# Cross-attention block on eight cores: three products as three f32r passes each, the first key range in two pieces, and a new mask test, bias and instruction orders

## The chip, the cores and the metric

One Trainium2 chip; the same program runs on all 8 of its cores, each on its own 4 of the 32 batch rows, and the cores exchange nothing. The metric is device time in microseconds (us) of the slowest core; lower is better. Engines: PE is TensorE (PEld its weight loads), DVE is VectorE, ACT is ScalarE, POOL is GpSimd, SP issues the transfers.

## The reference

Per batch row, with x of 56 x 256 and a context of 1500 keys x 128:

```
m = ctx @ W_mem.T;  p = softmax(x @ m.T / 16);  c = p @ m            # layer 0, over 1500 keys
g = sigmoid([x, c] @ W_gate.T + b);  x = rmsnorm(x + g * c) * w
q = layernorm(x) @ Wq / 8;  k, v = ctx @ Wkv                        # layer 1, 16 heads of 64
x = x + tanh(a) * (softmax(where(mask, q @ k.T, lowest)) @ v) @ Wo
x = x + tanh(f) * gelu(layernorm(x) @ W1) @ W2
```

Everything is float32. The mask is true for the last up to 375 keys of a row only, so attention of layer 1 needs just those 375 keys; a general path serves any other mask, and a test on the chip chooses between them.

## The kernel before

The code is written by hand for each engine, in one program with semaphores; each engine runs its list in order, and nothing is scheduled by a compiler. The four batch rows are handled as two halves of two rows (h = 0, 1), so that a tile of 2 x 64 padded tokens fills 128 partitions.

**Opening stage.** SP issues all loads (L242), in the order weights for the queries, mask, keys in three ranges of 500 for half 0 (`ctxT`), natural-order keys (`nat`), gate weights, and so on. PE first runs products on a constant (L1132, L1137), then layer 0's scores (`scores0`, L1174), transposes of keys (`context_T`, L1162) and probabilities (L1181), sums of context (`contexts0`, L1202), gate products, then layer 1's queries (L1253) and their product with Wk (`absorb`, L1267). ACT does the exponentials (`exp0`, L423) and copies (L412, L399 `context_hi`, L408 `values_hi`, L483 `queries_in`); DVE does maxima (L724), copies and the joining of the three ranges (`sums0`, L751, then L764 and L767); `any_attended` (L701) and `find_general` make the mask test.

**Attention of layer 1.** 28 tiles of 128 query rows by 375 keys. For each: scores (`score_tile`, L1281 to L1283), mask and row minimum on DVE (`masked`, L844), exponential on ACT (`exp_tile`, L493), reciprocal and `normalise` on DVE (L850, L855), transposes on PE (`probs_T`, L1294), a copy rounded to f32r on ACT (`probs_hi`, L502), the rest of the rounding on DVE (`probs_lo`, L861), and per group of two or three tiles `attend` (L1309 to L1311). Scores and `attend` are already "three f32r passes": with each operand split into hi (rounded to f32r) and lo (what was lost), hi*hi + hi*lo + lo*hi replaces one float32 product. The operands of `attend` are split on ACT (`values_hi`, L408) and POOL (`values_lo`, L317); for keys `context_hi` (L399) and `context_lo` (L309).

**Last stage.** `values` (L1325) multiplies by Wv, ACT copies the result (`values_in`, L513), `attention_out` (L1333) multiplies by Wo, `residual` and `hat2` (L868 to L878) do the layernorm with a step on POOL (L341), `rows2` (L1238) transposes it, `hidden` (L1349) multiplies by W1, ACT applies Gelu (`hidden_in`, L525), `feed_forward_out` (L1366) multiplies by W2, and `results` (L890, L896) adds and hands over to the output transfers (L286, L290). `attention_out`, `hidden` and `feed_forward_out` are float32 products. Half 1's last product is made in two halves of 128 columns, so that the first half is stored while the second is computed.

The order on each engine is a list of calls at the end of each block; in `fast()` these lists interleave the 28 tiles with the other work.

## Time and profile before

| | before |
|---|---|
| median of 3 runs | 115.55 us (115.06 to 115.92) |
| span of the profiled execution, slowest core (core 2) | 113.3 us |
| spans of the eight cores | 112.2 to 113.3 us |
| PE / PEld busy | 107.4 us (95%) / 94.4 us (83%) |
| DVE / ACT / POOL busy | 70.1 (62%) / 60.3 (53%) / 18.6 us (16%) |
| granted PE clock | 0.994 to 1.000 |

For the profiled execution the profile gives its own time as the span, from the first to the last instruction; the time of a run has 2.25 us more around it (115.55 less 113.3), if that execution was a median one. Busy time of PE is that of pipelined products whose ends are modelled, so how fast PE goes is read from the distance between starts, or from the pieces of the chain of waits, not from the duration of one.

### The profile page before, as it was taken

The numbers are of one execution on the slowest core, as the hardware profiler recorded it, in microseconds if no ns is written. First come the engines' busy times: TensorE is split into PE (matmuls) and PEld (weight loads), VectorE is DVE, ScalarE is ACT, GpSimd is POOL, SyncE is SP. The second block draws the span as 40 slices with busy tenths as digits, with TensorE's granted clock in tenths as the row PEclk, the third lists the DMA queues.
The fourth block names the chain that finished last, engine by engine and source line by source line (L and its number), as shares of the span: only waits on it lengthen the run. The fifth ranks groups of instructions, "written<-read, shape, count | busy, mean of one in ns | idle before, by whom it ended". The sixth has DMA issues, their size and how long they took to land.

```text
span 113.3 us, 2386 instructions; the slowest of 8 cores (112.2 to 113.3 us)
## 1 busy us (share of the span) xinstructions
PE 107.4 (95%) x838; PEld 94.4 (83%) x838; DVE 70.1 (62%) x215; ACT 60.3 (53%) x154; POOL 18.6 (16%) x28
## 2 busy tenths in 40 slices
PE   6959999999999999999999999999999999999980
PEld 6945488536998889999989999899999888989980
DVE  0074857268059999999659869999995511510120
ACT  5001931325976568667767878589985236131100
POOL 4000000033999400170000004400000010100000
PEclk9999999999999999999999999999999999999999
DMA  3989999999611817300027000000000000000021
GB/s 97 245 283 278 317 336 306 304 363 336 250 43 12 312 52 231 145 0 0 0 52 324 0 0 3 0 6 0 0 3 0 6 0 0 0 3 0 3 78 32
DMA packets 3482, 12.52 MB, mean 111 GB/s; under 512 B 389, under 2 KB 906, under 8 KB 3082
## 3 DMA queue, kind: packets, MB, share of 16 engines
q1 hardware_dynamic: 3466, 12.32, 33.4%
q8 instruction: 8, 0.13, 0.5%
q14 instruction: 8, 0.07, 0.2%
HBM read 12.06 MB, written 0.26 MB: 109 GB/s over the span
## 4 chain that ended last, share of the span: by engine, by line
PE 89%; DMA 6%; SPq 1%; issue 1%; DVE 0%
PE ps L1294 9%; PE ps L1253 7%; PE ps L1333 6%; PE ps L1366 6%; PE ps L1349 6%; DMA ctxT<-in_ctxt 6%; PE ps L1281 5%; PE ps L1174 5%; PE ps L1202 5%; PE ps L1309 5%; PE ps L1311 4%; PE ps L1310 4%; PE ps L1283 4%; PE ps L1282 4%; PE ps L1267 4%; PE ps L1325 3%
## 5 line engine op out<-in xcount | busy, mean ns | idle before, releaser
L493 ACT ACTIVATE ctxT<-ctxT,cmin 128x375 f32<-128x375 f32 x28 | 17.0, 609 | 5.9 <-DVE cmin L844 5.8
L861 DVE TENSOR_TENSOR pT_lo<-ps,pT_hi 125x384 fp32r<-125x384 f32 x28 | 15.1, 549 | 3.1 <-ACT pT_hi L502 3.0
L844 DVE CUSTOM_DVE_ANT_0 ctxT<-ps,mbias 128x375 f32<-128x375 f32 x28 | 15.1, 540 | 1.2 <-issue 0.9
L502 ACT ACTIVATE pT_hi<-ps 125x384 fp32r<-125x384 f32 x28 | 13.3, 487 | 2.6 <-PE ps L1294 2.5
L1294 PE MATMUL ps<-ident,ctxT 128*125 128x128 f32 x84 | 13.2, 276 | 0.1
L855 DVE TENSOR_SCALAR ctxT<-ctxT,rsum 128x375 f32<-128x375 f32 x28 | 13.0, 466 | 0.3
L1294 PEld LDWEIGHTS ps<-ident,ctxT 128*125 128x125 f32 x84 | 11.9, 187 | 0.7 <-issue 0.3
L1309 PE MATMUL ps<-pT_hi,cn_hi 125*128 125x256 f32 (+1 forms) x36 | 11.6, 323 | 0.1
L1311 PE MATMUL ps<-pT_hi,cn_lo 125*128 125x256 f32 (+1 forms) x36 | 10.8, 300 | 0.0
L1310 PE MATMUL ps<-pT_lo,cn_hi 125*128 125x256 f32 (+1 forms) x36 | 10.8, 300 | 0.0
L1281 PE MATMUL ps<-cT_hi,q_hi 128*128 128x376 f32 x28 | 10.7, 382 | 0.0
L1283 PE MATMUL ps<-cT_hi,q_lo 128*128 128x376 f32 x28 | 9.3, 334 | 0.0
L1282 PE MATMUL ps<-cT_lo,q_hi 128*128 128x376 f32 x28 | 9.3, 333 | 0.0
L1333 PE MATMUL ps<-wo,vT 128*128 128x256 f32 x32 | 8.2, 382 | 0.0
L1349 PEld LDWEIGHTS ps<-ffT,wq 128*128 128x128 f32 x64 | 7.6, 192 | 0.4
L1253 PEld LDWEIGHTS ps<-lnT,wq 128*128 128x128 f32 x64 | 7.4, 192 | 0.6 <-issue 0.4
L1253 PE MATMUL ps<-lnT,wq 128*128 128x112 f32 x64 | 7.7, 276 | 0.1
L507 ACT ACTIVATE oT<-ps 128x256 f32<-128x256 f32 (+1 forms) x12 | 5.1, 421 | 5.1 <-PE ps L1311 5.0
L1349 PE MATMUL ps<-ffT,wq 128*128 128x112 f32 x64 | 7.7, 274 | 0.0
L1366 PE MATMUL ps<-ctxT,vT 128*128 128x128 f32 (+1 forms) x48 | 7.7, 311 | 0.0
L1174 PE MATMUL ps<-ctxT,q0T 128*64 128x500 f32 x24 | 6.1, 602 | 1.4 <-DMA ctxT<-in_ctxt 1.4
L1309 PEld LDWEIGHTS ps<-pT_hi,cn_hi 125*128 125x128 f32 x36 | 6.8, 189 | 0.4 <-issue 0.2
(127 smaller groups left out, 199.2 us busy)
## 6 DMA issues: line engine op xcount, KB each, us to landing
ctxT<-in_ctxt SPq DMA_DIRECT2D x6, 500.0 KB, 10.7
ctx<-in_ctx SPq DMA_DIRECT2D x2, 768.0 KB, 18.9
wq<-in_wq SPq DMA_DIRECT2D x2, 512.0 KB, 15.2
ctxT<-in_w SPq DMA_DIRECT2D x1, 1024.0 KB, 6.6
wo<-in_wo SPq DMA_DIRECT2D x1, 1024.0 KB, 5.8
wq<-in_w SPq DMA_DIRECT2D x1, 1024.0 KB, 6.1
ctx<-in_nat SPq DMA_DIRECT2D x1, 512.0 KB, 10.3
wkT<-in_wkt SPq DMA_DIRECT2D x1, 512.0 KB, 17.1
```

The lines of the kernel that those rows point to most:

```text
L493: nc.scalar.activation(v, v, ACT.Exp, bias=cmin[:, n:n + 1], scale=-1.0, accum_out=sums[:, n:n + 1]).then_inc(a_exp, 1)
L844: v.tensor_tensor_reduce(out=sc[:, n % RING, :], in0=ps[:, SB[n % 2], ODD:ODD + CH], in1=mbias[:, b, :], scale=-1.0, scalar=-NEG, op0=ALU. ...
L861: v.tensor_tensor(pT_lo[0:KP, u % 2, :, cols], transposed(n), pT_hi[0:KP, u % 2, :, cols].bitcast(fp32), ALU.subtract).then_inc(v_pT, 1)
L1253: ins = mm(ps[:, QB[h][k], i * T:(i + 1) * T], wq[:, k, t, i * 128:(i + 1) * 128], lnT[:, t, :], start=(t == 0), stop=(t == DT - 1))
L1281: mm(bank, q_hi[:, b, cols], cT_hi[:, b, :], start=True, stop=False)
L1294: ins = tr(ps[0:KP, TBANK + n % TB, t * 128:(t + 1) * 128], sc[:, n % RING, t * KP:(t + 1) * KP], ident[:, :])
L1309: mm(ps[:, OB, 0:w], cn_hi[0:KP, b, t, :], hi, start=(t == 0), stop=False)
L1310: mm(ps[:, OB, 0:w], cn_hi[0:KP, b, t, :], lo, start=False, stop=False)
L1311: ins = mm(ps[:, OB, 0:w], cn_lo[0:KP, b, t, :], hi, start=False, stop=(t == KT - 1))
L1333: ins = mm(ps[:, ATTB[h], 0:D], vT[:, h, j].rearrange("p j s -> p (j s)"), wo[:, j, :], start=(j == 0), stop=(j == HP - 1))
L1349: ins = mm(ps[:, W1B[h][k], i * T:(i + 1) * T], w1[:, t, f * 128:(f + 1) * 128], ffT[:, t, :], start=(t == 0), stop=(t == DT - 1))
L1366: ins = mm(ps[:, bank, cols], h1T[:, h, f].rearrange("p j s -> p (j s)"), w2[:, f, cols], start=(f == 0), stop=(f == FT - 1))
```

## The change

1. `attention_out` of half 1 and `feed_forward_out` of both halves are made in three f32r passes. For that Wo and W2 are split: ACT makes the hi parts (`output_hi`, `second_hi`, four pieces of 128x512 each), POOL the lo parts (`output_lo`, `second_lo`, four each, only after `values_lo(1)`), all during the attention. The left operands are split in the last stage: `values_in` of half 1 writes hi and DVE makes lo (`values_lo` of DVE); after each Gelu an ACT copy (`hidden_hi`) and a DVE subtraction (`hidden_lo`).
2. Half 1's last product has its full 256 columns again, one result instruction and one output transfer.
3. Half 0's first key range arrives in two transfers of 256 KB (250 keys of both rows each) with a semaphore each; `first_scores` and `context_T` work on a piece at a time.
4. The mask lies as 16 rows of 375, so that one reduction suffices; a small product with a constant `parts`, `not_equal` and a maximum give the branch. The gate's bias is added by a product over 128 rows (row 0 of ones, the rest zero) instead of one row.
5. The lists of PE, ACT, DVE and POOL are put in another order throughout.

```diff
--- before.py
+++ after.py
             load(pack1[:, :], xt_wmem, pack1_in)
-            load(mrow[:, :], mask, mrow_in)
-            load_ctxT(0, 0)
+            load(mrow[:, :], mask.rearrange("b (c n) -> (b c) n", c=NCH), mrow_in)
+            for p in range(2):
+                load(ctxT_flat[:, p * BANK0:(p + 1) * BANK0], ctxt_in[0, 0, :, p * BANK0:(p + 1) * BANK0], first_in[p])
             load_ctxT(0, 1)
             load_ctxT(0, 2)
             load_natural()
             load(pack2[:, :], gate_w, pack2_in)
             load(pack3[:, :], gate_x, pack3_in)
+            sp.wait_ge(p_step, 3)
             load(bgate[0:1, :], bias_row, bias_in)
...
             load(w1[:, :, :], w1_in_d, w1_in)
-            sp.wait_ge(v_out, 1)
-            sp.dma_start(out[0], yd[:, 0, :]).then_inc(out_st, 16)
-            for k in range(2):
-                cols = slice(k * D // 2, (k + 1) * D // 2)
-                sp.wait_ge(v_out, k + 2)
-                sp.dma_start(out[1, :, cols], yd[:, 1, cols]).then_inc(out_st, 16)
-            sp.wait_ge(out_st, 16 * 3)
+            for h in range(HALVES):
+                sp.wait_ge(v_out, h + 1)
+                sp.dma_start(out[h], yd[:, h, :]).then_inc(out_st, 16)
+            sp.wait_ge(out_st, 16 * HALVES)
...
+            g.memset(first[:, :], 0.0).then_inc(p_step, 1)
+            g.memset(bgate[:, :], 0.0).then_inc(p_step, 1)
+            pool.wait_ge(p_step, 2)
+            g.memset(first[0:1, :], 1.0).then_inc(p_const, 1)
...
+            def second_lo(k):
+                part = w2[:, 2 * k:2 * k + 2, :]
+                pool.wait_ge(a_w2hi, k + 1)
+                g.tensor_tensor(w2_lo[:, 2 * k:2 * k + 2, :], part, w2_hi[:, 2 * k:2 * k + 2, :].bitcast(fp32),
+                                ALU.subtract).then_inc(p_w2lo, 1)
...
+            def output_lo(k):
+                part = slice(2 * k, 2 * k + 2)
+                pool.wait_ge(p_cn, 2)
+                pool.wait_ge(a_wohi, k + 1)
+                g.tensor_tensor(wo_lo[:, part, :], wo[:, part, :], wo_hi[:, part, :].bitcast(fp32),
+                                ALU.subtract).then_inc(p_wolo, 1)
...
+            context_lo(0)
             stats(0)
             row_scale(0)
             mask_bias(0)
+            mask_bias(1)
+            mask_bias(2)
             norm_scale(0)
-            mask_bias(1)
-            context_lo(0)
+            values_lo(0)
             context_lo(1)
-            values_lo(0)
-            mask_bias(2)
             general = is_general(nc.gpsimd)
             with pool.If(general == 0):
                 stats(1)
@@ -378,13 +433,29 @@
                 row_scale(1)
                 values_lo(1)
                 norm_scale(1)
+                output_lo(0)
+                output_lo(1)
+                output_lo(2)
+                output_lo(3)
+                second_lo(0)
+                second_lo(1)
+                second_lo(2)
+                second_lo(3)
+                value_pads(pe_s, TILES)
                 stats2(0)
+                hidden_pads(pe_o, len(GROUPS))
...
+            def output_hi(k):
+                act.wait_ge(wo_in, 16)
+                act.wait_ge(pe_c0[0], 3)
+                act.wait_ge(p_cn, 1)
+                nc.scalar.activation(wo_hi[:, 2 * k:2 * k + 2, :], wo[:, 2 * k:2 * k + 2, :],
+                                     ACT.Copy).then_inc(a_wohi, 1)
...
+                nc.scalar.activation(h_hi[:, h, 4 * k:4 * k + 4, :, 0:S], h1T[:, h, 4 * k:4 * k + 4, :, 0:S],
+                                     ACT.Copy).then_inc(a_hhi, 1)
 
...
             exp0(0, 0)
-            context_hi(0)
-            context_in(1, 0)
+            values_hi(0)
             exp0(0, 1)
             exp0(0, 2)
+            context_in(1, 0)
+            context_hi(0)
             gate_weights_in()
             weights0()
             gate(0)
-            values_hi(0)
             squares(0)
+            gate_rows_in()
             rows_in(0)
-            context_hi(1)
...
+            def values_lo(k):
+                dve.wait_ge(a_v, HALVES + k + 1)
+                v.tensor_tensor(v_lo[:, 4 * k:4 * k + 4, :, 0:S],
+                                ps[:, VB[1][k], 0:4 * T].rearrange("p (k j s) -> p k j s", k=4, j=J),
+                                v_hi[:, 4 * k:4 * k + 4, :, 0:S].bitcast(fp32), ALU.subtract).then_inc(v_vlo, 1)
...
+            def hidden_lo(h, k):
+                full = h1T[:, h, 4 * k:4 * k + 4, :, 0:S]
+                dve.wait_ge(a_hhi, 2 * h + k + 1)
+                v.tensor_tensor(h_lo[:, h, 4 * k:4 * k + 4, :, 0:S], full, h_hi[:, h, 4 * k:4 * k + 4, :, 0:S].bitcast(fp32),
+                                ALU.subtract).then_inc(v_hlo, 1)
...
+            def first_scores(p):
+
+                pe.wait_ge(v_q0, 1)
+                pe.wait_ge(first_in[p], 16)
+                for j in range(J):
+                    ins = mm(ps[SP * j:SP * j + SP, SET[0], p * BANK0 // 2:(p + 1) * BANK0 // 2],
+                             q0T[:, SP * j:SP * j + SP], first_keys(p, j), start=True, stop=True)
+                if p:
+                    ins.then_inc(pe_s0[0], 1)
 
...
-                ins = mm(ps[:, 7, 0:D], ones[0:1, :], bgate[0:1, :], start=False, stop=(h == 1))
+                ins = mm(ps[:, 7, 0:D], first[:, :], bgate[:, :], start=False, stop=(h == 1))
...
             def attention_out(h, part):
+                if h and part == 0:
+                    pe.wait_ge(v_pT, TILES - 2)
                 pe.wait_ge(wo_in, 16)
-                pe.wait_ge(a_v, 2 * h + part // 2 + 1)
+                if h:
+                    pe.wait_ge(p_wolo, 4)
+                    pe.wait_ge(p_vpad, 1)
+                    pe.wait_ge(v_vlo, part // 2 + 1)
+                else:
+                    pe.wait_ge(a_v, part // 2 + 1)
+                if h and part == 0:
+                    pe.wait_ge(v_pT, TILES - 2)
                 for j in range(2 * part, 2 * part + 2):
-                    ins = mm(ps[:, ATTB[h], 0:D], vT[:, h, j].rearrange("p j s -> p (j s)"), wo[:, j, :],
-                             start=(j == 0), stop=(j == HP - 1))
+                    if h:
+                        hi = v_hi[:, j].rearrange("p j s -> p (j s)")
+                        mm(ps[:, ATTB[1], 0:D], hi, wo_hi[:, j, :], start=(j == 0), stop=False)
+                        mm(ps[:, ATTB[1], 0:D], hi, wo_lo[:, j, :], start=False, stop=False)
+                        ins = mm(ps[:, ATTB[1], 0:D], v_lo[:, j].rearrange("p j s -> p (j s)"), wo_hi[:, j, :], start=False,
+                                 stop=(j == HP - 1))
+                    else:
+                        ins = mm(ps[:, ATTB[0], 0:D], vT[:, 0, j].rearrange("p j s -> p (j s)"), wo[:, j, :],
+                                 start=(j == 0), stop=(j == HP - 1))
                 if part == 3:
...
-                for f in fs:
-                    ins = mm(ps[:, bank, cols], h1T[:, h, f].rearrange("p j s -> p (j s)"), w2[:, f, cols],
-                             start=(f == 0), stop=(f == FT - 1))
-                if part == 3 or h and part == 1:
+                pe.wait_ge(p_w2lo, 4)
+                pe.wait_ge(p_hpad, 1)
+                pe.wait_ge(v_hlo, 2 * h + part // 2 + 1)
+                for f in range(2 * part, 2 * part + 2):
+                    hi = h_hi[:, h, f].rearrange("p j s -> p (j s)")
+                    lo = h_lo[:, h, f].rearrange("p j s -> p (j s)")
+                    mm(ps[:, YB[h], 0:D], hi, w2_hi[:, f, :], start=(f == 0), stop=False)
+                    mm(ps[:, YB[h], 0:D], hi, w2_lo[:, f, :], start=False, stop=False)
+                    ins = mm(ps[:, YB[h], 0:D], lo, w2_hi[:, f, :], start=False, stop=(f == FT - 1))
+                if part == 3:
                     ins.then_inc(pe_y, 1)
 
...
-            scores0(0, 0)
-            context_T(0, 1)
-            context_T(0, 0)
+            context_T(0, 1, 0)
+            context_T(0, 0, 0)
+            first_scores(0)
+            first_scores(1)
+            context_T(0, 1, 1)
+            context_T(0, 0, 1)
+            context_T(1, 0)
+            any_general()
+            scores0(0, 1)
+            probs0_T(0, 0)
             context_T(1, 1)
```

**On PE, last stage** (from the last `attend` on; L1325 and L1458 `values`, L1333 and L1477 to L1479 `attention_out`, L1238 and L1371 `rows2`, L1349 and L1498 `hidden`, L1366 and L1510 to L1512 `feed_forward_out`). Before:

```order
L1325 MATMUL ps<-oT,wv 64x112 x16
L1333 MATMUL ps<-wo,vT 128x256 x4
L1238 MATMUL ps<-ident,ya 128x128 x2
L1333 MATMUL ps<-wo,vT 128x256 x2
L1349 MATMUL ps<-ffT,wq 128x112 x4
L1333 MATMUL ps<-wo,vT 128x256 x2
L1349 MATMUL ps<-ffT,wq 128x112 x12
L1366 MATMUL ps<-ctxT,vT 128x256 x2
L1238 MATMUL ps<-ident,ya 128x128 x2
L1366 MATMUL ps<-ctxT,vT 128x256 x2
L1349 MATMUL ps<-ffT,wq 128x112 x4
L1366 MATMUL ps<-ctxT,vT 128x256 x2
```

Now, where "..." stands for seven more rounds of the three `attention_out` rows:

```order
L1458 MATMUL ps<-oT,wv 64x112 x16
L1371 MATMUL ps<-ident,ya 128x128 x2
L1477 MATMUL ps<-late,v_parts 128x256
L1478 MATMUL ps<-late,v_parts 128x256
L1479 MATMUL ps<-late,v_parts 128x256
...
L1498 MATMUL ps<-ffT,wq 128x112 x16
L1371 MATMUL ps<-ident,ya 128x128 x2
L1510 MATMUL ps<-late,h_hi 128x256
L1511 MATMUL ps<-rest_r,h_hi 128x256
L1512 MATMUL ps<-late,h_lo 128x256
...
L1498 MATMUL ps<-ffT,wq 128x112 x16
```

`rows2` of half 0 stands ahead of half 1's `attention_out`, which is no longer interleaved with `hidden`; after it come all of half 0's `hidden`, `rows2` of half 1, a quarter of `feed_forward_out`, all of half 1's `hidden`, and then the rest of both last products.

**On ACT, opening stage** (L408 and L479 `values_hi`, L412 and L483 `context_in`, L423 and L494 `exp0`, L399 and L470 `context_hi`, L428 and L499 `weights0`). Before:

```order
L412 ACTIVATE ctx<-ps 125x512
L423 ACTIVATE p,s<-ps,m 128x500
L399 ACTIVATE cT_hi<-ctxT 128x752
L412 ACTIVATE ctx<-ps 125x512
L423 ACTIVATE p,s<-ps,m 128x500 x2
L437 ACTIVATE wz<-ps 128x256
L428 ACTIVATE w<-m,nmax 128x3
L452 ACTIVATE ya<-ps 128x256
L408 ACTIVATE cn_hi<-ctx 125x768
```

Now:

```order
L483 ACTIVATE ctx<-ps 125x512
L494 ACTIVATE p,s<-ps,m 128x500
L479 ACTIVATE cn_hi<-ctx 125x768
L494 ACTIVATE p,s<-ps,m 128x500 x2
L483 ACTIVATE ctx<-ps 125x512
L470 ACTIVATE cT_hi<-ctxT 128x752
L508 ACTIVATE wz<-ps 128x256
L499 ACTIVATE w<-m,nmax 128x3
L523 ACTIVATE ya<-ps 128x256
```

`values_hi` of half 0 moved from behind the gate to ahead of the second exponential; `context_in(1, 0)` and `context_hi(0)` moved behind the third, just ahead of the copy of the gate's weights and `weights0`.

**On POOL, from the opening constants to the last stage** (L309 and L337 `context_lo`, L317 and L345 `values_lo`, L372 `output_lo`, L361 `second_lo`). Before:

```order
L303 MEMSET vT 128x32x8
L328 TENSOR_SCALAR small<-ssq 128x1
...
L337 TENSOR_TENSOR small<-small,neg_half 128x1
L322 TENSOR_SCALAR mbias<-mask_u 128x375
L309 TENSOR_TENSOR cT_lo<-ctxT,cT_hi 128x752 x2
L317 TENSOR_TENSOR cn_lo<-ctx,cn_hi 125x768
L322 TENSOR_SCALAR mbias<-mask_u 128x375
...
L317 TENSOR_TENSOR cn_lo<-ctx,cn_hi 125x768
L337 TENSOR_TENSOR small<-small,neg_half 128x1
L341 TENSOR_TENSOR small<-small,neg_half 128x1 x2
```

Now:

```order
L331 MEMSET vT 128x32x8
L337 TENSOR_TENSOR cT_lo<-ctxT,cT_hi 128x752
L378 TENSOR_SCALAR small<-ssq 128x1
...
L350 TENSOR_SCALAR mbias<-mask_u 128x375 x3
L387 TENSOR_TENSOR small<-small,neg_half 128x1
L345 TENSOR_TENSOR cn_lo<-ctx,cn_hi 125x768
L337 TENSOR_TENSOR cT_lo<-ctxT,cT_hi 128x752
...
L345 TENSOR_TENSOR cn_lo<-ctx,cn_hi 125x768
L387 TENSOR_TENSOR small<-small,neg_half 128x1
L372 TENSOR_TENSOR late<-wo,late 128x512 x4
L361 TENSOR_TENSOR rest_r<-ctxT,late 128x512 x4
```

`context_lo(0)` is the first of POOL's subtractions, ahead of the statistics of half 0, and eight more of 128x512 follow half 1's `values_lo`.

## Rows read from the trace of the kernel before

**Rows 1.** The page: the chain that ended last, shares by engine.

```profile
PE 89%; DMA 6%; SPq 1%; issue 1%; DVE 0%
```

**Rows 2.** Chain of waits, core 2, last stage: start us, us, what.

```profile
91.81 1.93 PE ps L1333 x8
93.75 0.22 PE ps L1238 x2
93.97 0.87 PE ps L1333 x4
96.59 2.66 PE ps L1349 x24
105.64 4.46 PE ps L1366 x36
110.12 0.35 DVE yd L896
```

**Rows 3.** Chain of waits, the same, one f32r pass of 256 columns.

```profile
87.23 0.12 PE ps L1310
```

**Rows 4.** Timeline, core 2: start us, us, engine, line, operation, shapes [idle before].

```profile
91.09 0.54 ACT L513 ACTIVATE vT<-ps 128x448 f32<-128x448 f32 x1 [0.48 <-PE ps L1325]
65.41 0.62 DVE L834 TENSOR_TENSOR q_lo<-ps,q_hi 128x448 fp32r<-128x448 f32 x1
106.55 0.48 DVE L890 SCALAR_TENSOR_TENSOR yd<-ps,gates,x 128x256 f32<-128x256 f32 x1 [5.77 <-PE ps L1366]
```

**Rows 5.** Windows: stretch, length, busy us (count) of PE PEld DVE ACT POOL, clock, DMA.

```profile
70.00:76.00 6.00, 5.91 (x36) 5.23 (x36) 5.79 (x18) 4.36 (x13) 1.96 (x2) 1.00 0.01 3
76.00:82.00 6.00, 6.00 (x45) 5.89 (x44) 5.78 (x22) 5.18 (x16) 0.00 (x0) 1.00 0.00 0
82.00:88.00 6.00, 6.00 (x45) 5.89 (x44) 4.69 (x14) 4.14 (x11) 0.00 (x0) 1.00 0.00 1
```

**Rows 6.** Instructions of L855 (`normalise`): ns min/median/max, first and last start.

```profile
L855 DVE TENSOR_SCALAR ctxT<-ctxT,rsum x28: 404/414/1645, 37.7 to 85.4; 128x375 f32<-128x375 f32 x28
```

**Rows 7.** Timeline, core 2, attention stage.

```profile
68.58 0.83 ACT L408 ACTIVATE cn_hi<-ctx 125x768 fp32r<-125x768 f32 x1
69.48 1.85 POOL L317 TENSOR_TENSOR cn_lo<-ctx,cn_hi 125x768 fp32r<-125x768 f32 x1 [19.04 <-ACT cn_hi L408]
69.90 1.65 DVE L855 TENSOR_SCALAR ctxT<-ctxT,rsum 128x375 f32<-128x375 f32 x1
```

**Rows 8.** Timeline of PE, core 2, then core 3: where the first scores start.

```profile
8.76 0.64 PE L1174 MATMUL ps<-ctxT,q0T 128*64 128x500 f32 x2 [1.43 <-DMA ctxT<-in_ctxt]
...
7.61 1.06 PE L1174 MATMUL ps<-ctxT,q0T 128*64 128x500 f32 x4
```

**Rows 9.** Transfers, core 2: destination, source, count, KB each, us from issue to landing.

```profile
ctx<-in_nat SPq DMA_DIRECT2D x1, 512.0 KB, 10.3
pack<-in_gate_w SPq DMA_DIRECT2D x1, 256.0 KB, 12.1
```

**Rows 10.** Timeline, core 2, opening stage.

```profile
2.93 0.48 SPq L242 DMA_DIRECT2D ctx<-in_nat  x1
3.44 1.07 SPq L242 DMA_DIRECT2D pack<-in_gate_w  x1
...
13.48 0.67 ACT L423 ACTIVATE p<-ps,m 128x500 f32<-128x500 f32 x1
...
15.83 1.03 PE L1155 MATMUL ps<-pack 128*128 128x256 f32 x4
...
17.94 0.15 DVE L751 CUSTOM_DVE_ANT_0 s_junk<-s,w 128x3 f32<-128x3 f32 x1
...
29.03 0.55 ACT L483 ACTIVATE qT<-ps 128x448 f32<-128x448 f32 x1
...
30.71 0.48 PE L1267 MATMUL ps<-qT,wkT 64*128 64x112 f32 x4
...
31.22 1.79 POOL L309 TENSOR_TENSOR cT_lo<-ctxT,cT_hi 128x752 fp32r<-128x752 f32 x1
```

More of the change, by code:

```diff
@@ L126, in xattn_kernel @@
         ident = sb("ident", [128, 128])
-        ones = sb("ones", [1, 128])
+        first = sb("first", [128, 128])
         warm = yd[:, 0, 0:128]
@@ L170, in xattn_kernel @@
         ctxT_in = [[sem(f"ctxT_in{h}{c}") for c in range(3)] for h in range(HALVES)]
+        first_in = [sem(f"first_in{p}") for p in range(2)]
         ctx_in_s = [sem(f"ctx_in{b}") for b in range(J, NB)]
@@ L387, in _ @@
                 general_inputs()
+                for k in range(4):
+                    output_lo(k)
+                for k in range(4):
+                    second_lo(k)
+                value_pads(a_o, TILES)
+                hidden_pads(a_o, TILES)
                 stats2(1)
@@ L561, in general_path @@
                 general_attention(1)
+                for k in range(4):
+                    output_hi(k)
+                for k in range(4):
+                    second_hi(k)
                 values_in(1, 0)
@@ L1075, in fast @@
                 hat2(0)
+                values_lo(0)
+                values_lo(1)
                 rows2_in(0)
```

375 lines of the change are left out of this document (210 added, 165 removed).

## The prediction

> **What bounds the kernel now.** I read the page first. The chain of waits is PE for 89% and transfers for 6% [rows 1], so almost everything that shortens PE's list shortens the kernel, unless PE is made to wait. Then the chain of the last stage: from 91.81 us on, piece follows piece with no engine but PE until the last result at 110.12 [rows 2]. The windows of the attention stage show why the middle is delicate: from 70 to 88 us PE is busy throughout, while DVE has 5.79, 5.78 and 4.69 of 6 us and ACT 4.36, 5.18 and 4.14 [rows 5]. So there PE is fed by two engines with little to spare: DVE has 1.74 us free in those 18, ACT 4.32. Last I read the opening, where cores differ: on core 2 PE waits 1.43 us for the first keys and starts their scores at 8.76, on core 3 at 7.61 without a wait [rows 8].
>
> **Time base.** The sum is made against the profiled span of 113.3 us. The median of the runs, 115.55, is 2.25 above it, and I add the changes to that.
>
> **Last stage, PE's work.** Two float32 products of 256 columns cost 0.87 us (four records), so one is 0.435 [rows 2]. One f32r pass costs 0.12, three are 0.36 [rows 3]. Half 1's `attention_out`: 8 x 0.435 = 3.48, and the first piece of four products lasted 1.93 where 1.74 is due, 0.19 of start-up that `rows2` will now pay; in its place 24 passes, 2.88: -0.60. Half 0's last product: -0.60. Half 1's was made in 128-column records: the piece of 36 records is 4.46, less 0.87 for its four wide ones gives 3.59 for 32 narrow ones, now 2.88: -0.71. Together **-1.9**.
>
> **What stands before and behind them.** The three passes need operands split late. `values_in` of the first half-tile is done at 91.09 + 0.54 = 91.63 [rows 4], the DVE subtraction of 128x448 costs 0.62 (that of `queries_lo`) [rows 4], so `attention_out` of half 1 can begin at 92.35 to 92.4. `rows2` fills 91.81 to 92.2 with its 0.22 [rows 2] and the 0.19. PE waits **+0.2**. The hidden values: `hidden` is 32 records per half-tile pair at 2.66 / 24 = 0.11, 3.55 per half [rows 2]. From 92.4: `attention_out` to 95.3, `hidden` of half 0 to 98.8. Gelu, hi copy and lo subtraction of the first half-tile start when its 16 records are done, at 97.1, and take 0.54 + 0.55 + 0.62 plus hand-overs, ready near 98.9; the layernorm of half 1 has from 95.3 to 98.8, 3.5 us, as much as it had before between 96.59 and `rows2` one 2.66 and one 0.88 piece later [rows 2]. PE comes to the first quarter of `feed_forward_out` at 99.0 after `rows2`: just covered, by about 0.1 us. The later splits have margins of 0.8 us and more, because all of half 1's `hidden` (3.55) and half 0's remaining 18 passes (2.16) lie between. The last result is 256 columns wide, 0.48 for 0.35 [rows 2, 4]: **+0.13**. One output transfer instead of two: 0, between -0.3 and +0.3, since only the transfer behind the last result counts. A first f32r pass after float32 work may cost up to 0.2 (the start-up above), 3 such places: **+0.2**, between 0 and 0.6. Sum of the last stage: -1.9 + 0.2 + 0.13 + 0.2 = **-1.4**, between -1.7 and -0.9.
>
> **Attention stage.** ACT gets eight copies of 128x512. The row for 128x768 is 0.83 [rows 7]; in proportion, and with a fixed part, one is about 0.6, 4.8 in all, about 3.0 of it between 70 and 85 us, where ACT had 4.32 free in 18. It fits, with delays of single hand-overs. POOL gets eight subtractions. Its 128x768 one took 1.85 [rows 7], so 1.23 each, 9.9 in all, back to back from about 72 us since they queue behind `values_lo(1)`. POOL has nothing else until 90 us, so its own time is hidden. What is not: `normalise` takes 0.41 at the median, but 1.65 once, at 69.90, and that is the one that met POOL's subtraction at 69.48 and ended with it, 1.24 late [rows 6, 7]. About 8 `normalise` fall between 72 and 85. A late one waits for what remains of a subtraction, 0 to 1.24. Between two lie about 1.2 to 2.5 us of other DVE work (mask, reciprocal, lo parts of 0.5 to 0.6), roughly one subtraction, so if the two alternate the wait is short. I take 0.35 per subtraction, 2.8 in all: nearer to the low end, because the new order puts `normalise` in pairs. DVE has 1.74 free there, and a piece of `attention_out` of 0.87 [rows 2] stands ahead of the last `attend`, of whose cover I count 0.6. 2.8 - 2.3 = **+0.5**, between 0 and +3.7 or more (below). That this stage gets faster I exclude beyond 0.3: PE is busy in it throughout.
>
> **Opening stage.** The two pieces of the first key range let PE start on half of it. On a core like core 3 nothing comes of it: PE was busy with its opening products up to the scores. On core 2, up to 1.1 us (8.76 against 7.61) could be won at that point, but the gate's weights were issued at 3.44 and landed 12.1 later, at 15.5, and PE's product with them began at 15.83 [rows 8 to 10]: it cannot move by more than 0.3. I take -0.25, between -0.3 and +0.48, the upper end being what SP needs to issue one more transfer ahead of all others (0.48 for `nat`) [rows 10]. The Trainium skill, page "SBUF — State Buffer", section "Summary: rules for kernel authors", says to move data in one transfer of all 128 partitions rather than several. By it the sum would have 0 or a loss here instead of the gain. ACT's order costs something: `queries_in` ran at 29.03, ahead of two exponentials, and `absorb` began at 30.71 [rows 10]. Behind two exponentials of 0.67 plus a short read-out each, 1.5 together, the copy is ready at 29.03 + 0.55 + 1.5 = 31.1: **+0.3**. The mask test (on DVE before the keys come) and the bias over 128 rows move work that lay beside waits: 0, since the gate product waits for DVE's copy behind it; without that cover each bias product would be 0.1 to 0.2 cheaper. Sum of the opening: **+0.05**, between -0.4 and +0.8, if POOL disturbs nothing.
>
> **Sum:** -1.4 + 0.5 + 0.05 = -0.85, a span of 112.4 and a time of **114.7 us**.
>
> **Rivals.**
> *Everything hides* (0.27). POOL and DVE alternate, the switches to f32r cost nothing, the copy of the queries is in time, the late core gains its 0.25: -1.9 + 0.33 - 0.25 = -1.8, **113.8**. For it: in rows 7 the 1.24 us late `normalise` left PE busy for 5.91 of 6 [rows 5]. Against: that was one, now it is eight.
>
> *The opening's join waits for POOL* (0.18). `context_lo(0)` is now POOL's first subtraction. `nat` was issued at 2.93 and landed 10.3 later, at 13.2; ACT's `values_hi(0)` (0.83) waits for it and the second exponential comes behind, at 14.1 for 13.48, then the third, two copies, and POOL starts at about 16.9 on 1.79 us of subtraction, until 18.7 [rows 7, 9, 10]. DVE's `sums0` was at 17.94 [rows 10] and reads two operands in SBUF. No row shows such an operation beside POOL; if it waits as `normalise` did, the join, the gate and all behind it are 0.8 to 1.0 later, with nothing on PE to fill. -0.85 + 0.9 = about 0, **115.6**. The Trainium skill, page "SBUF — State Buffer", section "Who interferes with whom", says that a DVE instruction with two SBUF inputs is blocked for the whole of a GpSimd instruction that reads SBUF, if that one began first. The trace agrees as to `normalise`, which has one such input (1.65 beside 0.41), and shows nothing on two.
>
> *POOL's eight subtractions make DVE the bound* (0.15). Place: `normalise`, 72 to 85 us. Price: up to 1.24 each. It decides from where the mean is over 0.6: 8 x 0.6 = 4.8 less 2.3 of slack is 2.5, which eats the 1.4 and gives the first 1.1 of loss. At 0.7 it is 5.6 - 2.3 - 1.4 = +1.9, **117.4**. For it: POOL runs without a pause there, and ACT is fuller too. Against: the pairs.
>
> **How the numbers follow.** My forecast has 0.40. Its own range is 114.0 to 115.4. What a measurement of this kernel can tell from no change is about 1%, 1.16 us: faster is below 114.4, slower above 116.7. Faster: 0.27 and a third of the forecast's 0.40, together 0.40. Slower: the last rival and the tails of the others, 0.17. The rest, 0.43, is within 1%. The range for 8 in 10 goes from just below "everything hides", 113.5, to 116.6, leaving out the last rival and a little on each side.
>
> **What the changed kernel's profile would show.** Right: three-pass pieces of 0.36 per product in the chain, 8.6 us for all 24 products; a last stage, from the end of `values` to the last result, of 16.9 us (18.31 before); `normalise` with a maximum above 1 us several times between 72 and 85 us, and PE idle there of about 0.5; PE's first scores earlier than 8 us on every core. Wrong: passes dearer than 0.12 as their weights change each time; PE waiting for `h_lo` at the first quarter of `feed_forward_out`, where my margin is 0.1; `sums0` or the first joins behind POOL's `cT_lo`; DVE without idle time from 72 us to the end of the attention, and PE's last `attend` groups waiting for it.

## The result: slower by 3.2 %

Before 115.73 us (median of 4 runs), changed 119.0 us (118.89 to 119.28, 4 runs): ratio 1.032, interval 1.029 to 1.036. I had forecast 114.7 and a range up to 116.6, so the sign was wrong as well as the size. The slowest core's span went from 113.3 to 117.4 us, and the chain of waits, which was PE for 89% [rows 1], is now PE for 70%:

```profile
PE 70%; DVE 10%; DMA 9%; issue 3%; SPq 2%; ACT 2%; POOL 0%; DVEq 0%; ACTq 0%
```

**Where it went.** Three points of PE's and DVE's lists divide the span: the first score tile, the last `attend` and the last result. They are read from the rows of single lines (count, ns min/median/max, first and last start), here core 1 of both kernels, before first:

```profile
L1281 PE MATMUL ps<-cT_hi,q_hi x28: 330/408/443, 33.2 to 81.9; 128*128 128x376 f32 x28
L1311 PE MATMUL ps<-pT_hi,cn_lo x36: 278/283/346, 44.0 to 89.1; 125*128 125x256 f32 x24, 125*128 125x384 f32 x12
L896 DVE SCALAR_TENSOR_TENSOR yd<-ps,gates,x x2: 351/351/351, 107.6 to 109.4; 128x128 f32<-128x128 f32 x2
```

```profile
L1414 PE MATMUL ps<-cT_hi,q_hi x28: 330/343/520, 35.8 to 85.1; 128*128 128x376 f32 x28
L1444 PE MATMUL ps<-pT_hi,cn_lo x36: 277/283/346, 46.6 to 95.0; 125*128 125x256 f32 x24, 125*128 125x384 f32 x12
L1004 DVE SCALAR_TENSOR_TENSOR yd<-ps,gates,x x2: 484/484/485, 111.2 to 114.1; 128x256 f32<-128x256 f32 x2
```

The same over all eight cores, in us, for every kernel of this study. "Opening" ends at the start of the first score tile, "attention" runs from there to the start of the last `attend` record, "last" from the start of the last `values` product to the start of the last result. Each is taken per core, then the median of the eight. About 1.7 us lie between the last two in every kernel. The profiled executions of e6, e10 and e13 had one core late by 2 us or more, which the medians leave out.

| kernel | ratio to before | opening | attention | last |
|---|---|---|---|---|
| before | 1 | 33.05 | 55.85 | 18.6 |
| changed | 1.032 | 35.15 | 59.2 | 17.4 |
| e1 zero fills | 1.018 | 35.05 | 57.3 (56.6 to 57.6) | 17.4 |
| e2 subtractions at 56 to 72 us | 1.021 | 34.9 | 57.8 | 17.4 |
| e3 `context_lo(0)` later | 1.032 | 34.9 | 59.1 | 17.4 |
| e4 `values_hi(0)` later | 1.031 | 34.9 | 59.2 | 17.3 |
| e5 before + last stage | 0.997 | 33.45 | 56.1 | 17.9 |
| e6 e5, wo's parts over `normalise` | 0.998 | 33.5 | 56.5 | 17.6 |
| e7 bias product back | 1.035 | 35.2 | 59.1 | 17.4 |
| e8, e17 opening orders back | 1.019, 1.024 | 34.05, 33.05 | 59.2, 59.1 | 17.4, 17.4 |
| e9 e5, low pass last | **0.986** | 33.3 | 56.1 | 16.9 |
| e10 before + two pieces | 1.005 | 33.5 | 55.9 | 18.6 |
| e11 before + mask, bias | 1.002 | 33.9 | 55.9 | 18.6 |
| e12 before + attention order | 1.003 | 33.3 | 56.1 | 18.6 |
| e13 POOL's opening order back | 1.034 | 34.75 | 59.6 | 17.4 |
| e14 e13 + `values_hi(0)` back | 1.035 | 34.8 | 59.6 | 17.4 |
| e15 e14 + subtractions last | 1.004 | 34.35 | 56.3 | 18.0 |
| e16 e14 + DVE, bias back | 1.028 | 34.2 | 59.6 | 17.4 |

So the opening lost 2.1 us and the attention stage 3.35. The last stage won 1.2 up to the start of the last result, 1.1 with that result, which now takes 0.48 for 0.35. The ratio intervals are 0.3 to 0.7 % to either side, and e8 and e17 are one kernel: its opening ended 1.0 us apart in two profiled executions. A difference in the opening column of less than a microsecond is therefore no finding by itself; in the same two executions the attention and last columns agree within 0.1.

**The attention stage after.** Windows of core 1 (stretch, length, busy us of PE PEld DVE ACT POOL), to be held against [rows 5]:

```profile
70.00:76.00 6.00, 6.00 (x60) 5.59 (x56) 5.36 (x20) 6.00 (x17) 4.32 (x4) 1.00 0.02 4
76.00:82.00 6.00, 4.49 (x26) 3.95 (x26) 6.00 (x17) 4.59 (x14) 6.00 (x5) 1.00 0.00 0
82.00:88.00 6.00, 5.21 (x39) 4.94 (x38) 6.00 (x18) 4.23 (x14) 3.15 (x4) 1.00 0.01 1
```

From 76 us on DVE is full, and PE idles 2.3 us in twelve. The timeline of the same core, POOL first, then DVE's `normalise` (start, us; two in a row are one line, x2):

```profile
74.31 5.24 POOL L372 TENSOR_TENSOR late<-wo,late 128x512 fp32r<-128x512 f32 x4
79.51 5.33 POOL L361 TENSOR_TENSOR rest_r<-ctxT,late 128x512 fp32r<-128x512 f32 x4
...
74.56 1.24 DVE L958 TENSOR_SCALAR ctxT<-ctxT,rsum 128x375 f32<-128x375 f32 x1
77.23 2.54 DVE L958 TENSOR_SCALAR ctxT<-ctxT,rsum 128x375 f32<-128x375 f32 x2
81.69 2.03 DVE L958 TENSOR_SCALAR ctxT<-ctxT,rsum 128x375 f32<-128x375 f32 x2
```

One `normalise` is 0.41 [rows 6]. The five took 5.81 instead of 2.05: 3.8 us of holding ("holding" is the time by which an instruction on DVE takes longer beside one of POOL). POOL's instructions are 1.3 each, so its boundaries lie near 75.6, 76.9, 78.2 and 79.5. The pair at 77.23 ended at 79.77, 0.2 behind the boundary at 79.5: the first waited for the one at 78.2, and before the second could start, POOL's next subtraction was under way, so it waited for that one whole.

**The opening after.** Core 1, the two waits in it:

```profile
14.39 0.85 ACT L479 ACTIVATE cn_hi<-ctx 125x768 fp32r<-125x768 f32 x1 [3.39 <-DMA ctx<-in_nat]
...
15.95 0.70 PE L1316 MATMUL ps<-ident,p 128*125 128x128 f32 x4 [0.80 <-ACT p L494]
...
17.85 1.80 POOL L337 TENSOR_TENSOR cT_lo<-ctxT,cT_hi 128x752 fp32r<-128x752 f32 x1 [14.61 <-ACT cT_hi L470]
...
18.60 1.07 DVE L854 CUSTOM_DVE_ANT_0 s_junk<-s,w 128x3 f32<-128x3 f32 x1
...
21.58 0.33 PE L1358 MATMUL ps<-ident,c 128*128 128x128 f32 x1 [0.67 <-DVE c L870]
```

ACT stands idle for 3.39 us before `values_hi(0)`, which waits for the transfer of `nat`, and the second exponential stands behind it; then the 0.15 us sum of [rows 10] takes 1.07 and ends with POOL's subtraction.

**The last stage after** (core 1): the chain of waits shows no wait at the first quarter of the feed-forward product, and passes of 0.12 each. The last line is from the timeline: the wait for the low part of the values.

```profile
100.80 3.56 PE ps L1498 x32
104.36 0.22 PE ps L1371 x2
104.58 0.35 PE ps L1510
104.93 0.12 PE ps L1511
105.05 0.12 PE ps L1512
...
97.74 0.36 PE L1477 MATMUL ps<-late,v_parts 128*128 128x256 f32 x1 [0.28 <-DVE v_parts L969]
```

### The profile page after: what moved, and what is told of

It reads as the page before. It is cut to its first block, busy times and chain, and to the rows that moved or that the text cites. A ratio compares the mean times of both kernels' runs of the same rounds, so it can differ in the third digit from the quotient of the medians.

```text
span 117.4 us, 2459 instructions; the slowest of 8 cores (115.9 to 117.4 us)
## 1 busy us (share of the span) xinstructions
PE 106.9 (91%) x850; PEld 94.1 (80%) x850; DVE 75.6 (64%) x217; ACT 65.7 (56%) x166; POOL 31.2 (27%) x44
## 4 chain that ended last, share of the span: by engine, by line
PE 70%; DVE 10%; DMA 9%; issue 3%; SPq 2%; ACT 2%; POOL 0%; DVEq 0%; ACTq 0%
DMA ctx<-in_nat 9%; PE ps L1427 7%; PE ps L1386 6%; PE ps L1498 6%; PE ps L1442 4%; PE ps L1414 4%; PE ps L1443 4%; PE ps L1444 4%; PE ps L1400 4%; PE ps L1416 3%; PE ps L1415 3%; PE ps L1335 3%; PE ps L1309 2%; PE ps L1316 2%; PE ps L1482 2%
## 5 line engine op out<-in xcount | busy, mean ns | idle before, releaser
L964 DVE TENSOR_TENSOR pT_lo<-ps,pT_hi 125x384 fp32r<-125x384 f32 x28 | 14.6, 549 | 1.7 <-ACT pT_hi L573 1.7
L958 DVE TENSOR_SCALAR ctxT<-ctxT,rsum 128x375 f32<-128x375 f32 x28 | 15.1, 550 | 0.1
L573 ACT ACTIVATE pT_hi<-ps 125x384 fp32r<-125x384 f32 x28 | 12.8, 490 | 3.3 <-PE ps L1427 3.3
L345 POOL TENSOR_TENSOR cn_lo<-ctx,cn_hi 125x768 fp32r<-125x768 f32 x2 | 3.8, 1903 | 19.0 <-ACT cn_hi L479 19.0
L337 POOL TENSOR_TENSOR cT_lo<-ctxT,cT_hi 128x752 fp32r<-128x752 f32 x2 | 3.6, 1799 | 15.8 <-ACT cT_hi L470 15.8
L1498 PE MATMUL ps<-ffT,wq 128*128 128x112 f32 x64 | 7.4, 274 | 0.0
L1498 PEld LDWEIGHTS ps<-ffT,wq 128*128 128x128 f32 x64 | 7.3, 192 | 0.0
L1443 PEld LDWEIGHTS ps<-pT_lo,cn_hi 125*128 125x128 f32 x36 | 6.8, 189 | 0.0
```

The lines of the kernel that those rows point to most:

```text
L958: v.tensor_scalar(p, p, rsum[:, n:n + 1], None, ALU.mult).then_inc(v_prob, 1)
L964: v.tensor_tensor(pT_lo[0:KP, u % 2, :, cols], transposed(n), pT_hi[0:KP, u % 2, :, cols].bitcast(fp32), ALU.subtract).then_inc(v_pT, 1)
L1443: mm(ps[:, OB, 0:w], cn_hi[0:KP, b, t, :], lo, start=False, stop=False)
L1498: ins = mm(ps[:, W1B[h][k], i * T:(i + 1) * T], w1[:, t, f * 128:(f + 1) * 128], ffT[:, t, :], start=(t == 0), stop=(t == DT - 1))
```

## The experiments

**e1, e2: is it the subtractions, and does their place matter?** e1 puts a zero fill in place of each subtraction, e2 moves ScalarE's copies, and with them POOL's work, forward:

```diff
 e1, POOL, second_lo and output_lo
-g.tensor_tensor(wo_lo[:, part, :], wo[:, part, :], wo_hi[:, part, :].bitcast(fp32), ALU.subtract)
+g.memset(wo_lo[:, part, :].bitcast(fp32), 0.0)
 e2, ACT, fast()
 rows_in(1)
+values_hi(1)
...
+output_hi(2)
 exp_tile(13)
...
+output_hi(3)
 probs_hi(12)
+second_hi(0)
```

The other three `second_hi` follow in e2 up to `exp_tile(17)`, each taken away from its later place.

> The changed kernel with POOL's eight subtractions (low parts of wo and w2) replaced by eight zero fills of the same tiles at the same places, so the low parts of two weight matrices are left out of the result. Theory A (a normalise issued while POOL subtracts is held until POOL's instruction ends, 3.8 us of holding in three stretches of 74 to 84 us, of which PE loses 2.7): the mean normalise falls from 550 to about 430 ns, the stretch from the last score tile to the last attend falls from 9.85 to about 7.3 us, time 119.0 - 2.6 = 116.4 us. Theory B (ScalarE's eight copies and the new attention order are what costs): within 0.5 of 119.0 us.

> The changed kernel with all its arithmetic; only ScalarE's order differs: the high part of half 1's values and the eight copies of wo and w2 stand between 54 and 70 us instead of 54 to 83, so that POOL's eight subtractions can run from about 57 to 70 us, where DVE has 2 us free in each 10 and not none. Theory A (holds cost only where DVE has no slack): about 117.0 us, the 3.8 us of holds move to 57 to 70 us and half of them hide. Theory B (ScalarE's copies cost, wherever they stand): 119 us, since ScalarE has the same work. A third outcome, over 119.5: ScalarE then delays half 1's queries and the score tiles wait.

e1 took 1.4 points of ratio back, and 1.9 us of the attention stage, less than theory A's 2.6. Its timeline shows why, first on core 0, then on core 1:

```profile
73.33 2.12 POOL L371 MEMSET late<- 128x512 f32 x4
...
73.59 1.40 DVE L956 TENSOR_SCALAR ctxT<-ctxT,rsum 128x375 f32<-128x375 f32 x1
...
74.28 1.91 POOL L371 MEMSET late<- 128x512 f32 x4
74.54 2.33 DVE L956 TENSOR_SCALAR ctxT<-ctxT,rsum 128x375 f32<-128x375 f32 x1
76.14 0.52 POOL L361 MEMSET rest_r<- 128x512 f32 x1
77.44 0.40 PEld L1425 LDWEIGHTS ps<-ident,ctxT 128*125 128x125 f32 x3 [1.60 <-DVE ctxT L956]
```

A zero fill holds `normalise` too, and not for one fill alone: on core 1 one `normalise` took 2.33 us and ended 0.2 after the fifth fill, and PE waited 1.60 for it. This one wait explains why the attention stage of e1 differs between cores: it is 56.6 with a wait of 0.67 (cores 0, 3, 4), 57.1 with 1.13 (core 2), 57.5 to 57.6 with 1.60 (the others). Less the wait it is 55.9 to 56.0 on every core, as before the change. So e1 understates the price of the subtractions, and by this working next to nothing of the stage's loss is left for the order and the copies. e2 took 1.4 us back in the stage, its ratio 1.021 where 117.0 of 115.7 would be 1.011: between the theories. At 56 to 72 us DVE had room for only a part of the holds; PE idled 0.9 us on a `normalise` at 57 us. Theory B, that the copies are what costs wherever they stand, falls, as ScalarE has the same work in e2.

**e5, e6, e9: the last stage on the kernel before, POOL out of the way.** e5 is before with the three-pass products; on POOL

```diff
 norm_scale(1)
+value_pads(pe_s, TILES)
+pool.wait_ge(v_prob, TILES)
+output_lo(0)
...
+output_lo(3)
 stats2(0)
+hidden_pads(pe_o, len(GROUPS))
+second_lo(0)
...
+second_lo(3)
 stats2(1)
```

where the wait is the one for the last `normalise`. e6 lacks that line and has `value_pads` behind `output_lo(3)`. PE's list in both is that of before, with `rows2(0)` behind half of `attention_out(1)` and not ahead of it.

> The kernel before with only the last stage of the change: three passes for half 1's projection and both last products. Opening, mask test and the order of the attention stage are those of before. ScalarE's copies of wo stand at 52 to 66 us, those of w2 at 87 to 93 us, and POOL's eight subtractions wait for the last normalise (85 us) instead of running over it. Theory A (only normalise is held, and only while POOL subtracts): no normalise is held, PE's attention stage stays at 55.9 us (first score tile to last attend), the last stage keeps its 1.25 us of gain, so 115.0 - 1.2 = 113.8 us. Rival G (the copies and the switches of the attention stage cost by themselves): 114.7 to 115.3 us.

> The kernel of the run before in this set, but POOL's four subtractions for wo run as soon as half 1's values are split (71 to 77 us), over the normalises. Theory A: about 1.6 us of holds where DVE has no slack, so 1.0 to 1.3 us slower than the run before in this set: 114.9 us. Rival G: the same time as the run before in this set.

e5's attention stage is 56.1 us, 0.25 above before: theory A holds there, and ScalarE's copies, in the places that they have in e5, cost 0.25 at most. But the last stage is 17.9, not 17.4, and the time only 0.3 % better. The timeline (core 5) says what was missing:

```profile
91.53 0.55 DVE L971 TENSOR_SCALAR ya<-x,mv,small 128x256 f32<-128x256 f32 x1 [1.00 <-POOL small L372]
...
92.00 1.13 DVE L953 TENSOR_TENSOR v_parts<-ps,v_parts 128x448 fp32r<-128x448 f32 x2
...
92.86 0.35 PE L1448 MATMUL ps<-late,v_parts 128*128 128x256 f32 x1 [1.06 <-DVE v_parts L953]
```

POOL's small step of the statistics stood behind its four subtractions, `hat2` behind it, the low part of the values behind that. That is not all of it: in e6 POOL is free at this point, and PE still waits 0.80 us for the low part and has a last stage of 17.6. The other 0.2 may be the place of `rows2(0)`, which in the changed kernel fills part of this wait; no run shows it alone.

e6 was only 0.4 us longer than e5 in the attention stage, not 1.0 to 1.3. Its rows (core 0) say why:

```profile
72.08 5.25 POOL L353 TENSOR_TENSOR late<-wo,late 128x512 fp32r<-128x512 f32 x4
...
72.61 0.97 DVE L941 TENSOR_SCALAR ctxT<-ctxT,rsum 128x375 f32<-128x375 f32 x1
...
75.42 0.76 DVE L941 TENSOR_SCALAR ctxT<-ctxT,rsum 128x375 f32<-128x375 f32 x1
```

In the old order the `normalise` come singly. Two of them met the four subtractions and were held 0.9 us together, 0.22 per subtraction, where the changed kernel, with its pairs, has 0.47.

e9 takes the need for the low part away from the front:

```diff
 PE, attention_out(1, part)
 mm(..., hi, wo_hi[:, j, :], start=(j == 0), stop=False)
 mm(..., hi, wo_lo[:, j, :], start=False, stop=False)
-mm(..., v_lo[:, j], wo_hi[:, j, :], ...)
 PE, fast()
 attention_out(1, 3)
 rows2(0)
+attention_out_lo(0)
+attention_out_lo(1)
```

The two new calls are the eight passes of `v_lo` by `wo_hi`. Two smaller things change with them: `rows2(0)` moves behind the fourth quarter, and each quarter waits only for its own piece of `wo_lo`.

> The kernel of e5 (before, with the three-pass last stage and POOL's subtractions behind the last normalise) with one more edit: the third pass of half 1's projection, which needs the low part of the values, is taken out of each product and done for all eight at the end, behind the transposes of half 0's rows. In e5 PE waited 1.1 us for that low part, since its DVE step stood behind a step held by the start of statistics. Theory A (that wait is all that e5 lacks against the last stage of the changed kernel): last stage 17.0 to 17.2 us instead of 17.9, 0.8 us less, ratio to before 0.990, 114.0 us. Rival (the wait returns in front of the transposes or of the feed-forward): no faster than e5, 0.997.

It is the best kernel of the study: 113.91 us, ratio 0.986 (0.982 to 0.989), last stage 16.9 us. PE (core 1) starts at 91.46, and the low part is made beside it from 91.58 on:

```profile
91.46 0.35 PE L1446 MATMUL ps<-late,v_parts 128*128 128x256 f32 x1
...
91.58 1.13 DVE L953 TENSOR_TENSOR v_parts<-ps,v_parts 128x448 fp32r<-128x448 f32 x2
```

**e12, e15: the rest of the attention stage.** e12 is before with the order of ScalarE, DVE and PE in the attention stage alone. e15 is the changed kernel with POOL's list of e5 and two opening steps back (below).

> The kernel before with the new order of the attention stage alone on ScalarE, DVE and PE, without a copy or subtraction more. Theory K (the order of the changed kernel by itself costs about what is left when its subtractions are zero fills, 56.95 - 55.9 = 1.0 us, since e5 shows ScalarE's copies cost only 0.2): the stretch from the first score tile to the last attend takes 56.6 to 56.9 us, time 0.7 to 1.0 us above before, 115.8 us. Rival L (the order is neutral, and the copies in their places are the cost): the same as before, 115.0 us.

> The kernel of e14, and POOL's eight subtractions behind the last normalise as in e5. Theory A: 1.4 to 1.6 us less than e14, 116.0 us, as in the run with zero fills; what then stays above e9 is pieces, mask, order and the wait for the low part of the values. Rival (in the new order other waits appear at once, the projection waits for POOL): 116.8 us or more.

e12: 0.25 us in the stage, 0.3 % in time (interval -0.03 to 0.55 %), so theory K's 1.0 falls; the order is nearly neutral. e15: 56.3 us in the stage against 59.6 in e14, from which it differs in nothing but POOL's last list, and 3.3 us less in time, more than twice what theory A expected. With complete arithmetic the eight subtractions over `normalise` cost **3.3 us**, more than e1 showed, as its own fills had held. Its windows (core 5):

```profile
70.00:76.00 6.00, 6.00 (x40) 5.88 (x40) 5.28 (x20) 6.00 (x18) 2.58 (x2) 1.00 0.01 4
76.00:82.00 6.00, 6.00 (x44) 5.90 (x44) 5.76 (x21) 6.00 (x18) 0.31 (x1) 1.00 0.01 1
```

PE is full again where it had 4.49 of 6, with the copies of ScalarE unmoved. The 3.3 is all that the stage lost in the changed kernel (3.35). What e15 still has above before, 0.45, is either the order and the copies (up to 0.25 each, e12 and e5) or POOL's opening list, with which e13, e14 and e16 are 0.4 longer in this stage than the changed kernel (below). The runs do not separate them.

**e3, e4, e7, e8: the opening, one step at a time and together.**

```diff
 e3, POOL                     e4, ACT                     e7, PE
-context_lo(0)                exp0(0, 0)                  gate_rows(1)
 stats(0)                    -values_hi(0)               -gate_bias(1)
 row_scale(0)                 ...                         scores0(1, 2)
+context_lo(0)                gate(0)                     rows1(0)
 mask_bias(0)                +values_hi(0)               +gate_bias(1)
 e8: ACT's, POOL's opening lists, DVE's maxima0(1, .) and gate_bias(1) all as before
```

> The changed kernel with POOL's first large subtraction (low part of half 0's last keys) behind the two small steps of the statistics, at about 25 us instead of 17.9. Theory C (the short sum in the opening is held until that subtraction ends): the sum takes 0.15 us instead of 1.07, the first score tile starts 0.7 to 0.9 us earlier, time 118.2 us. Rival D (the gate chain waits for other things anyway): 119.0 us.

> The changed kernel with ScalarE's high part of half 0's values put back behind the first gate, so that the second and third exponentials of the opening don't stand behind a copy that waits 1.8 to 3.4 us for its transfer. Theory E (the exponentials wait for that transfer): PE's wait of 0.2 to 0.8 us for the second exponential goes, and the next ones come sooner, first score tile 0.8 us earlier, time 118.2 us. Rival F: the third maximum on DVE sets that stretch, so 0.2 us or less, 118.8 to 119.0 us.

> The changed kernel with one step of PE put back: the second bias product stands again between the transposes of the normalised rows and the queries of half 0. Theory H (PE waits 0.69 us for the transposed rows because the product that filled this wait was moved ahead): the first score tile starts 0.6 to 0.7 us earlier, 118.3 us. Rival: the product's turn only moves the wait elsewhere, 119.0 us.

> The changed kernel with the opening's orders of ScalarE, POOL, DVE (maxima of half 1) and that bias product as before; the two pieces of the first key range, the mask test and the wide bias stay. Theory (three orders together cost the opening its 2.1 us: the copy ahead of the exponentials 0.5, the held short sum 0.7 to 0.9, the moved bias product 0.7): first score tile at 33.0 us instead of 35.15, 117.0 us. Rival (the pieces, the mask test or the wide bias cost it): first score tile after 34 us, 118 us or more.

None of the single edits moved the time beyond its interval; all orders together took 1.35 points of ratio away in e8 (interval 1.015 to 1.023, clear of the changed kernel's) and 0.8 in e17 (1.017 to 1.031, which overlaps it). In e3 the sum was short again, but the hold had a new victim (core 0):

```profile
24.33 1.78 POOL L337 TENSOR_TENSOR cT_lo<-ctxT,cT_hi 128x752 fp32r<-128x752 f32 x1
24.46 1.79 DVE L921 TENSOR_SCALAR ya<-x,mv,small 128x256 f32<-128x256 f32 x1 [0.16 <-POOL small L383]
```

The normalised rows took 1.79 where they need 0.41.

**e10, e11: the parts of the opening that are not order.**

```diff
 e10, SP:  -load_ctxT(0, 0)   +two loads of 250 KB into ctxT_flat     PE: scores and transposes by piece,
           the first half of the transposes ahead of the scores
 e11, SP:  mrow as 16 rows    DVE: find_general() gone     PE: any_f x parts, first x bgate over 128 rows
```

> The kernel before with the first key range in two pieces alone (its transfers, its transposes and scores by piece), everything else as before. My prediction gave it a gain of 0.25 us. Theory I (two transfers of 250 KB land together 0.8 us later than the one of 500 KB, 8.2 against 7.4 us, and all behind them 0.3 to 1 us later): 0.3 to 0.6 us slower than before, 115.5 us, first score tile at 33.5. Rival (the later landings of the changed kernel are only spread between executions): 114.8 to 115.1 us.

> The kernel before with the mask test on 16 rows, its count on PE and the bias as a product over 128 rows alone. Prediction: within 0.2 us of before. Theory J (the small transfer of the mask, 16 rows, and the wait of the load queue cost the keys' landing): 0.3 to 0.5 us slower, 115.5 us. Rival: the same, 115.0 us.

e10 costs 0.54 % (0.15 to 0.93), 0.6 us, where I had booked a gain of 0.25. The landings of e10 alone do not prove theory I: the second piece was in at 7.8 us (median of cores, issue plus time to landing) against 7.4 to 7.9 for the whole range in the five executions with neither the pieces nor the new mask. All profiled executions together say more. The range was in at 8.1 us with the new mask alone (e11), and at 7.9 to 8.7, mostly 8.2, in the twelve that have both. So the changed kernel's first key range is complete about 0.7 us later than before. How this divides between the pieces and the mask stays open, and it need not cost: e17 has 8.2 and an opening as short as before. e10 also puts half of the transposes ahead of the scores, so that its 0.6 us can be the later landing or this order. The mask test and bias are within noise in time (e11, 0.16 %).

**e13, e14, e16, e17: which orders?** e13 gives POOL's opening list back alone, e14 adds e4's edit, e16 adds DVE's maxima and e7's edit to that, e17 is e8 again.

> The changed kernel with POOL's opening order alone as before: its first large subtraction (half 0's last keys) stands behind the first two mask biases, at about 31 us, where no DVE step with two operands of SBUF is due, and not at 25 us as in e3, where it held the normalisation of the rows instead of the short sum. Theory C2 (the short sum's hold is worth its full length once it is not handed on): first score tile 0.8 us earlier than 35.15, 118.2 us. Rival D2 (the gate chain has other limits, as e3 seemed to say): 34.9 or later, 118.8 us.

> The kernel of e13, and ScalarE's copy of half 0's values behind the first gate again. Theory (the copy costs 0.5 us of PE and more on cores whose transfer is late, and its cost adds to the hold): first score tile at 33.9 us, 117.5 us, the same as e8, so the other two orders that e8 put back are worth nothing. Rival: they are worth 0.3 or more, so this run ends at 117.9 us or later.

> The kernel of e14 (POOL's opening order and ScalarE's copy of half 0's values as before) with DVE's maxima of half 1 behind the normalised rows and PE's second bias product behind their transposes, as before. In e14 PE waits 0.7 us for the transposed rows and in e8 0.3. Theory H2 (the bias product fills that wait once the rows themselves come early, which they did not in e7): first score tile 0.5 to 0.7 us earlier than e14, 34.1 us, as e8. Rival (the rest of e8, ScalarE's order of copies and exponentials, is what its 0.7 us are): the same as e14, 34.7 us.

> The kernel of e8 once more beside e16 on the same chip, since the first score tile of one kernel moves by some tenths from one execution to the next with the landing of the first keys: if theory H2 holds, e16 and this agree within 0.3 us in the first score tile and 0.4 % in time; if the rival holds, this one is 0.5 us or more ahead.

e13 and e14 gave nothing in time. With no hold in the opening (the sum is 0.15 again in e14) the first score tile came 0.4 us earlier, but the attention stage was 0.4 longer. Part of POOL's opening work now lies over the first `normalise`: on core 3 of e14 their first two pairs took

```profile
38.09 1.31 DVE L958 TENSOR_SCALAR ctxT<-ctxT,rsum 128x375 f32<-128x375 f32 x2
39.51 0.97 DVE L958 TENSOR_SCALAR ctxT<-ctxT,rsum 128x375 f32<-128x375 f32 x2
```

where the changed kernel has 0.74 for each. And PE's wait of 0.7 us for the transposed rows stays in both. e16 came 0.4 points below the changed kernel, and its rows (core 5) show what still stands in the way:

```profile
25.74 0.60 PE L1352 MATMUL ps<-bgate,first 128*128 128x256 f32 x2
...
26.37 0.38 ACT L516 ACTIVATE x<-ps 128x256 f32<-128x256 f32 x1 [3.11 <-PE ps L1352]
...
26.65 0.44 ACT L540 ACTIVATE lnT<-ps,rows 128x112 f32<-128x112 f32 x1
27.24 1.45 PE L1386 MATMUL ps<-lnT,wq 128*128 128x112 f32 x11 [0.90 <-ACT lnT L540]
```

ScalarE's new list has the copy of the bias product ahead of the copy of the rows. With the product back in its old place ScalarE waits for it, and the rows wait behind. The product's place on PE and the copy's place on ScalarE are one decision; e7 undid half of it. Between theory H2 and its rival e16 does not decide: its first score tile is 0.15 us behind e8's and 1.15 behind that of e17, the same kernel. Of all opening edits the full set (e8, e17) gave the most. How its 0.9 to 1.6 us divide among the orders stays open, and single edits cannot tell, since they interact.

## Why the prediction was wrong, by its own steps

- **Last stage, -1.4: right in mechanism, -1.1 measured** (the -1.4 has the wider result of +0.13 in it). Passes of 0.12, no wait at the first quarter, 0.3 us of wait for the low part of the values against +0.2. Where the other 0.2 went was not traced.
- **Attention stage, +0.5: this step failed.** Mechanism and place were named (a `normalise` ends with POOL's subtraction); both sizes were wrong. (1) I took 0.35 per subtraction, "nearer to the low end, because the new order puts `normalise` in pairs". Measured is 3.8 / 8 = 0.47, and the pairs made it worse, not better: in both pairs the second `normalise` met the next subtraction, and single ones had 0.22 (e6). (2) I subtracted 2.3 of slack. Of 3.8 us held PE lost 3.3 (e14 to e15), so only 0.5 was there. DVE's 1.74 free us in [rows 5] lay mostly in 82 to 88 us (1.31); in 76 to 82 it had 0.22. The two errors, 1.0 and 1.8, are the 2.8 between +0.5 and the 3.35 measured.
- **Opening, +0.05: this step failed, by 2.1.** The pieces: -0.25 taken, about +0.6 measured (e10). The Trainium skill, page "SBUF — State Buffer", section "Summary: rules for kernel authors", prefers one transfer to several where transfers are the limit; e10's 0.54 % agrees, though its order on PE changed too. The moved bias product: "0" was wrong in kind. I asked what covers it and not what it covered: before, it stood where PE would have waited for the transposed rows (0.7 us of wait there in the changed kernel, none before). `values_hi(0)` ahead of two exponentials was priced only inside a rival; it made PE wait 0.80 on core 1. The +0.3 for ScalarE's copy of the queries was not tested alone. What these cost as single steps is not shown (e3, e4, e7, e13); as a set they are 0.9 to 1.6 us, which with the 0.6 of e10 is 1.5 to 2.2 of the 2.1.
- **Rival "the opening's join waits for POOL" (0.18): it happened**, 0.15 to 1.07 us, but its price of 0.9 did not hold. In e3 the hold only moved to another step; in e13 it was gone, and of the 0.4 us won at the first score tile nothing was left behind the attention stage. The Trainium skill's rule in section "Who interferes with whom" of the same page, on a step with two SBUF inputs, agrees with the 1.07.
- **Rival "POOL's eight subtractions make DVE the bound" (0.15): it happened too**, at a mean of 0.47 and not 0.6, since the slack it took off was too large. I gave the two rivals 0.33 together and never their sum, +1.9 and +0.9, with the pieces on top; both start from one fact, that POOL's large steps had moved onto DVE's. Counted as one case with that chance, the range would have had to reach 118 by the prediction's own prices, and even that lies below 119.0.
- **"Everything hides" (0.27)** had one 1.24 us hold as its support; one hold that hides says nothing of five within ten microseconds.

## What to carry over

Before moving work to POOL, list DVE's steps of the kind that a row already shows being held and put POOL's behind the last of them: the same eight subtractions cost 3.3 us of the attention stage at 74 to 85 us and 0.25 or less of it behind the last `normalise` (there they cost up to 0.5 of the last stage until e9 changed the order of its passes). Take slack from the window in which the stall falls, never from the stage. When a step is moved on one engine, ask which wait it had been filling, and which copy on another engine stands in the order of its arrival. In products of several passes, take the pass whose operand is latest last for all tiles at once: 1.0 us of the last stage here (e5 to e9, with two smaller changes beside it).
